# Two heads of an attention pair on separate 64-row halves of the matmul array, guided scores summed from two matmuls

**Profile.** The page is one execution under the profiler, slowest core; times in us unless marked ns, Lnnn a source line. Parts: engine busy times, 40 slices in busy tenths (PEclk is TensorE's granted clock), DMA queues, the critical chain, the costliest instruction groups (busy, mean ns, idle before and its releaser), DMA issues.

```text
span 393.2 us, 6714 instructions
## 1 busy us (share of the span) xinstructions
PE 371.8 (95%) x2234; PEld 254.0 (65%) x2234; DVE 302.9 (77%) x900; ACT 229.3 (58%) x451; POOL 125.5 (32%) x173
## 2 busy tenths in 40 slices
PE   8998999999999999999999999999889899999995
PEld 7666587655665665655665665663445588888884
DVE  2869999987987997997898897893004368999955
ACT  4966344775775775775775685685765836443100
POOL 8577757113203303303303303383493200000000
PEclk9999999999999999999999999999979999999999
DMA  7152540632621521530530648000000000000003
GB/s 214 28 100 37 94 68 4 100 63 36 97 36 30 91 47 24 90 56 12 95 62 5 96 75 319 0 3 4 2 0 3 0 3 0 0 3 0 3 0 107
DMA packets 12907, 19.70 MB, mean 50 GB/s; under 512 B 5492, under 2 KB 8564, under 8 KB 12872
## 3 DMA queue, kind: packets, MB, share of 16 engines
q1 hardware_dynamic: 10328, 18.18, 23.0%
q0 software_dynamic: 1536, 1.07, 1.6%
q10 hardware_dynamic: 1008, 0.02, 0.1%
HBM read 5.26 MB, written 1.05 MB: 16 GB/s over the span
## 4 chain that ended last, share of the span: by engine, by line
PE 68%; DVE 21%; ACT 6%; POOL 3%; issue 2%; DVEq 0%; POOLq 0%; ACTq 0%
PE ps L935 16%; PE ps L961 13%; PE ps L900 12%; DVE ps L1268 12%; PE ps L863 7%; PE ps L765 5%; PE ps L767 5%; PE ps L766 5%; DVE mpart L1261 3%; PE ps L922 2%; ACT pr L713 2%; DVE mpart L1268 2%; PE ps L773 1%; PE ps L847 1%; POOL wu_lo L549 1%
## 5 line engine op out<-in xcount | busy, mean ns | idle before, releaser
L713 ACT ACTIVATE pr<-ps 128x512 f32<-128x512 f32 (+2 forms) x320 | 154.7, 571 | 76.7 <-PE ps L961 75.8
L1268 DVE CUSTOM_DVE_ANT_0 ps<-ps,causal 128x512 f32<-128x512 f32 (+3 forms) x256 | 144.9, 616 | 17.4 <-PE ps L900 16.6
L961 PE MATMUL ps<-q_st,k_st 67*128 67x512 f32 (+7 forms) x384 | 123.4, 366 | 0.3 <-ACT pr L713 0.3
L900 PE MATMUL ps<-k_st,q_st 65*128 65x512 f32 (+7 forms) x384 | 119.3, 364 | 3.4 <-DVE mpart L1268 2.9
L961 PEld LDWEIGHTS ps<-q_st,k_st 67*128 67x128 f32 (+1 forms) x384 | 68.5, 191 | 39.8 <-issue 19.9
L900 PEld LDWEIGHTS ps<-k_st,q_st 115*128 115x128 f32 (+1 forms) x384 | 67.4, 190 | 25.4 <-DVE mpart L1268 15.6
L935 PE MATMUL ps<-pr,vx 128*32 128x512 f32 (+3 forms) x768 | 74.3, 498 | 1.9 <-ACT o_sb L699 1.0
L558 POOL TENSOR_SCALAR_AFFINE_SELECT pr<-pr 128x512 f32<-128x512 f32 x64 | 40.5, 634 | 88.6 <-ACT pr L713 88.3
L1261 DVE TENSOR_REDUCE mpart<-ps 128x1 f32<-128x384 f32 (+2 forms) x96 | 54.9, 596 | 6.8 <-PE ps L900 6.7
L935 PEld LDWEIGHTS ps<-pr,vx 128*32 128x32 f32 x768 | 19.5, 109 | 32.2 <-issue 19.4
L1268 DVE DVE_READ_ACCUMULATOR2_ANT mpart<- 128x1 f32 x256 | 36.2, 141 | 0.0
(11 more groups left out here) (190 smaller groups left out, 495.5 us busy)
## 6 DMA issues: line engine op xcount, KB each, us to landing
q_st<-base_hiq SPq DMA_DIRECT2D x28, 64.0 KB
k_st<-base_hik SPq DMA_DIRECT2D x28, 64.0 KB
q_st<-feat_hiq SPq DMA_DIRECT2D x28, 64.0 KB
k_st<-feat_hik SPq DMA_DIRECT2D x28, 64.0 KB
x_sb<-_attn_hidden_states_dram SPq DMA_DIRECT2D x4, 256.0 KB, 5.1
raw<-in_L_ffn_w_gate_dram SPq DMA_DIRECT2D x1, 1024.0 KB, 4.9
raw<-in_L_ffn_w_up_dram SPq DMA_DIRECT2D x1, 1024.0 KB, 7.1
wd<-in_L_ffn_w_down_dram SPq DMA_DIRECT2D x1, 1024.0 KB, 9.2
```

What stands on the lines that cost most here:

```text
L713: act.activation(pr[:, s % NP, 2 * hh + vs[0]:2 * hh + vs[-1] + 1, d:BANK], src, ACT.Exp, scale=SCALE).then_inc(exp_done, 1)
L900: mm = pe.matmul(ps[:, slot, at:at + n], q_st[b][0:rows, hh, i * P:(i + 1) * P], k_st[b][0:rows, hh, first:first + n], start=(v == v0), st ...
L961: mm = pe.matmul(ps[:, bank, j * width:(j + 1) * width], k_st[b][0:rows, hh, kt * P:(kt + 1) * P], q_st[b][0:rows, hh, q:q + width], start ...
L1268: ins = dve.tensor_tensor_reduce(out=ps[:, slot, at:at + n], in0=ps[:, slot, at:at + n], in1=causal[:, BANK - n:BANK], scale=1.0, scalar=- ...
```

**Timings so far.**

| | us |
|---|---|
| time, median of 3 runs (lowest, highest) | 396.59 (395.32, 397.03) |
| span of the profiled execution | 393.2 |
| PE (TensorE matmul) busy | 371.8 (95%) |
| PEld (weight loads) busy | 254.0 (65%) |
| DVE (VectorE) busy | 302.9 (77%) |
| ACT (ScalarE) busy | 229.3 (58%) |
| POOL (GpSimd) busy | 125.5 (32%) |
| chain that ended last | PE 68%, DVE 21%, ACT 6%, POOL 3% |

**Reference program.**

```python
scores = einsum('bhid,bhjd->bhij', q, k) / sqrt(hd)
splat_attn = (einsum('bhin,bhjn->bhij', amp_b * qg, kg)
              + directional_strength * einsum('bhin,bhjn->bhij', amp_b * qg * qd, kg * kd))
gsa_scores = scores + position_sensitivity * splat_attn
std_out = out_proj(softmax(where(mask, scores, neg)))
gsa_out = out_proj(softmax(where(mask, gsa_scores, neg)))
x = layernorm(x + (1.0 - blend) * std_out + blend * gsa_out)
h = silu(x @ w_gate) * (x @ w_up)        # hidden width 1024
x = layernorm(x + keep_2_largest_of_4(h) @ w_down)
```

**Patch.** Head 0 of a pair now has rows 0 to 63 of `q_st` and `k_st`, head 1 rows 64 to 127, and the second index of these tiles no longer is the head but the part: 0 for q and k, 1 for the features. Each holds 48 rows, and behind them two for the maximum. The plain value of a head is one matmul over part 0. The guided value is two matmuls, of part 0 and of part 1, that add up in one bank. `two_heads` issues them for both heads in turn, for maxima as for scores, and takes two banks at a time. Items of maxima are ordered and dealt out in twos. The rows for the maxima are filled by four DMAs in place of two, and the buffers are prepared by one memset in place of three.

```diff
@@ -41,10 +41,10 @@
     TPG = BANK // P
     SPL = 2 * NS
     assert KC == 2 and SPL == HD and HPC * HD == P and G == 2
-    BASE, FEAT = 0, 67
-    M_ROW, D_ROW = 65, FEAT + 3 * SPL
-    ZERO = 3 * HD
-    PLAIN, GUIDED = M_ROW, D_ROW
+    HEAD_ROWS = P // KC
+    SUM_ROWS = 3 * HD
+    MAX_ROW = SUM_ROWS
+    assert SPL == HD and MAX_ROW + 2 <= HEAD_ROWS
     NB = 3
     NP = 4
     PV_LAG = 2
@@ -68,7 +68,7 @@
...
-        return [(hh, v, d, w) for hh in range(2) for v in ([(0, 1)] if w <= HALF else [(0,), (1,)])]
+        return [(hh, v, d, w) for v in ([(0, 1)] if w <= HALF else [(0,), (1,)]) for hh in range(2)]
...
-        return [("max", p, hh, i, c, v, nv) for tiles in groups for hh in range(KC) for i in tiles
+        return [("max", p, hh, i, c, v, nv) for tiles in groups for i in tiles
                 for c, piece in enumerate(row_pieces(i))
-                for v, nv in (((0, 2),) if max(piece[1], HALF) <= HALF else ((0, 1), (1, 1)))]
+                for v, nv in (((0, 2),) if max(piece[1], HALF) <= HALF else ((0, 1), (1, 1)))
+                for hh in range(KC)]
...
         while sent < len(stream) and run_m - m_start < run_t * total_m / total_t:
-            here.append(stream[sent])
-            run_m += cost_m[sent]
-            sent += 1
+            here += stream[sent:sent + KC]
+            run_m += sum(cost_m[sent:sent + KC])
+            sent += KC
...
-            for dst, src, row in {"bq": ((q_st, base_hi[0], BASE), (q_st, base_hi[0], BASE + HD), (q_st, base_lo[0], BASE + 2 * HD)),
-                                  "bk": ((k_st, base_hi[1], BASE), (k_st, base_lo[1], BASE + HD), (k_st, base_hi[1], BASE + 2 * HD)),
-                                  "fq": ((q_st, feat_hi[0], FEAT), (q_st, feat_hi[0], FEAT + HD), (q_st, feat_lo[0], FEAT + 2 * HD)),
-                                  "fk": ((k_st, feat_hi[1], FEAT), (k_st, feat_lo[1], FEAT + HD), (k_st, feat_hi[1], FEAT + 2 * HD))}[part]:
-                queue.dma_start(dst[b][row:row + HD, hh, cols].bitcast(F32),
+            dst, srcs = {"bq": (q_st, (base_hi[0], base_hi[0], base_lo[0])), "bk": (k_st, (base_hi[1], base_lo[1], base_hi[1])),
+                         "fq": (q_st, (feat_hi[0], feat_hi[0], feat_lo[0])), "fk": (k_st, (feat_hi[1], feat_lo[1], feat_hi[1]))}[part]
+            for n, src in enumerate(srcs):
+                row = HEAD_ROWS * hh + HD * n
+                queue.dma_start(dst[b][row:row + HD, int(part[0] == "f"), cols].bitcast(F32),
                                 src[r:r + HD, c, cols].bitcast(F32)).then_inc(done, 16)
...
-                    if p >= NB:
-                        b = p % NB
-                        sp.dma_start(q_st[b][M_ROW:M_ROW + 2, hh, :].bitcast(F32),
-                                     k_st[b][ZERO:ZERO + 2, hh, :].bitcast(F32)).then_inc(st_loaded[b][hh], 16)
 
...
@@ -467,10 +465,7 @@
         def _(pool):
             def constant_rows(b):
 
-                for n, (tile, rows, value) in enumerate(((q_st[b], slice(0, 128), 0.0), (k_st[b], slice(0, 64), 0.0),
-                                                         (k_st[b], slice(64, 128), 1.0))):
-                    pool.memset(tile[rows].bitcast(F32), value).then_inc(reused[b], 1)
-                    pool.wait_ge(reused[b], n + 1)
+                pool.memset(k_st[b][:].bitcast(F32), 1.0).then_inc(reused[b], 1)
 
             pool.memset(ident[:], 0.0).then_inc(consts, 1)
             pool.wait_ge(consts, 1)
@@ -561,9 +556,11 @@
             def maxima(p):
 
                 pool.wait_ge(ring_free, ring_at[("turn_max", p)] + 1)
-                for row, first in ((M_ROW, 0), (D_ROW, 32)):
-                    pool.dma_start(q_st[p % NB][row:row + 2, :, :].bitcast(F32),
-                                   m_t[first:first + 32, p % 2, :]).then_inc(m_loaded, 16)
+                for part in range(2):
+                    for hh in range(KC):
+                        row, first = HEAD_ROWS * hh + MAX_ROW, 2 * T * (KC * part + hh)
+                        pool.dma_start(q_st[p % NB][row:row + 2, part, :].bitcast(F32),
+                                       m_t[first:first + 2 * T, p % 2, :]).then_inc(m_loaded, 16)
 
             def blend_sum(p, g):
 
@@ -865,45 +862,68 @@
 
...
             seen = []
 
+            def two_heads(outs, v, rows, b, stationary, moving, first):
+
+                mms = []
+                for part in range(v + 1):
+                    for hh, out in enumerate(outs):
+                        at = HEAD_ROWS * hh
+                        mms.append(pe.matmul(out, stationary[b][at:at + rows, part, :][:, first[0]:first[0] + P],
+                                             moving[b][at:at + rows, part, :][:, first[1]:first[1] + first[2]],
+                                             start=(first[3] and part == 0), stop=(part == v), skip_group_check=True))
+                return mms[-KC:]
+
+            def ring_slot(r):
+
+                slot = ring_bank[r]
+                if latest(ring_bank, r, slot):
+                    pe.wait_ge(ring_free, latest(ring_bank, r, slot))
+                else:
+                    prior = latest(A_BANK, len(A_FIRST), slot) - 1
+                    bank_free(pe, A_USES, A_READ, A_ACT, A_DVE, a_act, a_dve, None, prior)
+                return slot
+
+            def maxima_of(it):
+
+                _, p, _, i, c, v0, nv = it
+                b = p % NB
+                r = ring_at[it]
+                assert all(ring[r + hh] == ("max", p, hh, i, c, v0, nv) for hh in range(KC))
+                slots = [ring_slot(r + hh) for hh in range(KC)]
+                if p == 0:
+
+                    for hf in range(i // TPG + 1):
+                        for loaded in [base_in] + [feat_in] * (v0 + nv - 1):
+                            if (loaded, hf) not in seen:
+                                seen.append((loaded, hf))
+                                for hh in range(KC):
+                                    pe.wait_ge(loaded[hf][hh], 16 * 6)
+                elif i == 0 and v0 == 0:
+                    for hh in range(KC):
+                        pe.wait_ge(st_loaded[b][hh], loads(b, p // NB + 1))
+                first, n, _ = row_pieces(i)[c]
+                for v in range(v0, v0 + nv):
+                    at = (v - v0) * max(n, HALF)
+                    mms = two_heads([ps[:, slot, at:at + n] for slot in slots], v, SUM_ROWS, b, q_st, k_st,
+                                    (i * P, first, n, v == v0))
+                for mm in mms:
+                    mm.then_inc(ring_full, 1)
+
             def item(it):
...
                 if it[0] == "max":
-                    _, p, hh, i, c, v0, nv = it
-                    b = p % NB
-                    if p == 0:
-
...
-                    first, n, _ = row_pieces(i)[c]
-                    for v in range(v0, v0 + nv):
-                        at = (v - v0) * max(n, HALF)
-                        rows = (PLAIN, GUIDED)[v]
-                        mm = pe.matmul(ps[:, slot, at:at + n], q_st[b][0:rows, hh, i * P:(i + 1) * P],
-                                       k_st[b][0:rows, hh, first:first + n], start=(v == v0), stop=True,
-                                       skip_group_check=(v > v0))
-                elif it[0] == "turn_max":
+                    if it[2] == 0:
+                        maxima_of(it)
+                    return
+                slot = ring_slot(ring_at[it])
+                if it[0] == "turn_max":
                     p = it[1]
                     pe.wait_ge(rows_ready, p + 1)
-                    mm = pe.transpose(ps[0:64, slot, 0:P], mrow[:].rearrange("p a b h t -> p (a b h t)"), ident[:])
+                    mm = pe.transpose(ps[0:64, slot, 0:P], mrow[:].rearrange("p a h b t -> p (a h b t)"), ident[:])
...
@@ -943,32 +963,33 @@
 
                 p, g, kt = steps[s]
                 b, n = p % NB, parts_by[s] + t
-                hh, vs, d, width = parts[s][t]
-                bank = score_bank[n]
+                _, vs, d, width = parts[s][t]
+                banks = score_bank[n:n + KC]
                 if s % SPP == 0 and t == 0:
 
-                    pe.wait_ge(m_loaded, 32 * (p + 1))
-
-                if latest(score_bank, n, bank):
-                    pe.wait_ge(exp_done, latest(score_bank, n, bank))
-                else:
-                    pe.wait_ge(a_act, A_ACT[-1])
-                    pe.wait_ge(a_dve, A_DVE[-1])
-                if bank < NR:
-                    pe.wait_ge(ring_free, latest(ring_bank, few, bank))
+                    pe.wait_ge(m_loaded, 64 * (p + 1))
+                    pe.wait_ge(reused[b], 1)
+
+                for hh, bank in enumerate(banks):
+                    if latest(score_bank, n + hh, bank):
+                        pe.wait_ge(exp_done, latest(score_bank, n + hh, bank))
+                    else:
+                        pe.wait_ge(a_act, A_ACT[-1])
+                        pe.wait_ge(a_dve, A_DVE[-1])
+                    if bank < NR:
```

(93 more changed lines are left out.)

**Forecast.** TensorE was taken to bound the pair loop from 60 to 250 us, with VectorE setting the pace after the change. Saving 17 us there and some 4 at the loop's end gave 396.6 - 21 = 375.6 us, predicted as 376, range 365 to 391.

**Outcome.** Run time went up by 25.8%.

The changed kernel takes 503.04 us (median of 4 runs, 495.83 to 507.37) against 396.19 us for the kernel before (median of 4, 395.32 to 397.03): slower by about 107 us. Two of the four runs of the changed kernel were in the chip's slow state; the ratio of the fast runs is 1.258, with a 95% interval of 1.252 to 1.264, which is a loss of about 102 us.

The account below looks back on a forecast made before the run.

Parts of the forecast that it names:

- TensorE bounds the loop, VectorE is next: Pair loop, 60 to 250 us: TensorE is the bound, busy 184.3 of 190 us, with VectorE busy 165.3.
- The row halves share the array: Scores and maxima: matmuls on separate row halves run side by side as separate columns do, so four matmul times become three.
- strongest counter-case of the prediction: Scores and maxima: halves don't overlap, 384 more matmuls at 0.316 us add 121 us, about 517 us; 0.11 for slower.
- 61 us less TensorE work: Scores and maxima: TensorE work falls from 242.7 to about 182 us, not all of it on the path.
- Waiting for two banks leaves VectorE and ScalarE some gaps; 190 us become 173: Pair loop, 60 to 250 us: VectorE's work allows 165 us at best; gaps from awaiting two banks make it 173, 17 less.

**Why the prediction was wrong.**

**The main cause.** The largest part of the loss of 107 us comes with the handing over in twos, not with the row halves. With the full-array matmuls of the old kernel and only the new order, dealing and waits the kernel took 455.7 us, 59 us more than before; with the same order of the heads but banks and items taken one at a time it took 398.2 us. In between, on the old matmuls: items in twos with each bank awaited singly 421.6 us, both banks awaited 446.4 us, and maxima rows turned twice as many items later 455.7 us. The changed kernel has the row halves on top, and takes 503.0 us. The single steps are single runs.

| kernel | us | step |
|---|---|---|
| before | 396.2 | |
| + heads in turn | 398.2 | +2 |
| + items dealt in twos | 421.6 | +23 |
| + both banks awaited first | 446.4 | +25 |
| + maxima rows turned later | 455.7 | +9 |
| + row halves (the change) | 503.0 | +47 |

The sizes depend on the order of the steps. The halves alone cost 38 us (433.2 us), and the twos on top of them 70. With the maxima rows turned early the halves cost 24 us (446.4 to 470.3), not 47. By the two lowest runs of the changed kernel (mean 498.0 us) the last step of the table is 42 us.

**How the loss arises.** The profiled span grew by 105 us (393.2 to 498.3). TensorE was idle for 74.0 us of it, where it had been for 21.4, and busy for 424.3 where it had been for 371.8. So one half of the loss is waiting, and the other is busy time. In the busy time the clock has a large part. The mean clock was 0.845, which by its two levels means that 31% of the span, 154 us, ran at 1.2 GHz (8 us before). Four maxima matmuls took 1.05 us there and 0.63 at 2.4 GHz, so by this estimate the clock may account for some 60 us of the loss, less where TensorE wasn't what the others waited for. With the twos on the old matmuls, the same working gives 52 us at the lower level and some 18 of the 59 us.

**"TensorE bounds the loop, VectorE is next": right.** Before the change 512-column matmuls followed each other every 0.23 us without gaps, and TensorE was busy in 145.7 of 150 us.

**"The row halves share the array": right.** Two matmuls on different halves start at the same moment and the next two 0.23 us later, so two cost what one did. The strongest counter-case of the prediction was no overlap and about 517 us. The measured time came near it by accident: that mechanism isn't there. The Trainium skill, "TensorE: Matmul & The Clock Gate", Part 3: Packing small matmuls, says that several matmuls can run at the same time in the same array, each at its own tile position. By the 0.23 us above, the trace agrees.

**"61 us less TensorE work": wrong in size.** The base was wrong: 242.7 us adds up two groups of matmuls that overlap each other, since each record contains a tail (0.39 us recorded against 0.23 from start to start). At least one of the two was under way for only 172.6 us, a quarter of which is 43, not 61. For the same reason a change without overlap would have cost about 86 us (384 matmuls at 172.6 / 768 = 0.225 us) and not 121. That alone doesn't undo the forecast: with a quarter of the 127.8 us that fall into the 190 us, TensorE would have been at about 152 us instead of 135, still under VectorE's 165. What was measured is no saving: 181.9 us, with nearly half of the middle of the loop (46% from 100 to 250 us) at 1.2 GHz. How much of the 43 us would have shown at the full clock no run says. The halves alone, in the old order, made the kernel 38 us slower (433.2 us): matmuls that stand next to each other there often need the same half, and then the extra matmul for the guided values is work that nothing hides.

**"Waiting for two banks leaves VectorE and ScalarE some gaps; 190 us become 173": the step that failed.** The gaps were named and priced at 8 us over the 165 us of VectorE's own work. A pair of scores needs two of three banks, so beside the bank being read only one can be full while TensorE waits. Where ScalarE had run eight exponentials in a row (4.03 us), it runs two and then waits 0.16 to 2.33 us with the twos on the old matmuls; its idle time before the exponentials grew from 76.7 to 169.9 us in the changed kernel. The program gives TensorE one fixed order, so while it waits for a score bank, the maxima behind it wait too, and VectorE, which was to set the pace, stands idle: its idle time before the maxima grew from 24.2 to 116.5 us, nearly all of it ended by the maxima's matmuls. A row of before might have warned: ScalarE was busy for only 125 of 190 us and TensorE hardly ever waited for it, with three banks taken singly. On the old matmuls, awaiting both banks instead of each its own took the kernel from 421.6 to 446.4 us.

**What wasn't thought of: the granted clock.** It was 1.00 in the loop before, and the forecast had no term for its fall. Before it fell in the changed kernel, TensorE had been idle for 3.23 us, waiting for the maxima rows; it then stayed at 1.2 GHz for 13 us of nearly unbroken work. Another fall, at 227 us, had only short waits ahead of it (TensorE busy for 6.84 of 9 us). With the maxima rows turned earlier the kernel took 470.3 us, 33 us less than the median and 26 less than the lowest run of the changed kernel, though TensorE's recorded idle time for them was 15.7 us in all; the same edit on the full-array matmuls saved 9 us. So in these runs the late rows cost more with the halves than without. Adding 140 full-array matmuls (75.8 us busy) moved the changed kernel by only 8 us, to 511.2 us, with the clock up from 0.845 to 0.912 and 17 us given back by the products with the values.

**What wasn't thought of: a constant that changed its meaning.** The turn of the maxima rows counted down once per item and now counts down once per two items. It slid to the boundary between pairs, its DMAs (four instead of two) were issued as the next pair began, and TensorE was idle for them six times, for up to 3.4 us.

**What stays open.** Why the clock falls isn't shown. More idle time goes with it where only the order changed (49.7 us idle and 0.943, against 21.4 and 0.990). But idle time alone doesn't explain it: with the halves alone TensorE was idle for just 17.1 us and the clock was 0.955; and with maxima of 48 rows and scores of 67 in the old order it was 0.60 while TensorE was recorded busy in 150 of 150 us. That run also had a slower alternation of forms, so it doesn't show that few rows are the reason. How each step divides between work, clock and waits isn't settled either, beyond the estimate above. A version with the halves side by side but with banks awaited one by one and items mixed singly wasn't tried.

**What to carry to other kernels.**

When a change hands buffers over in sets, count the sets that fit, not the buffers: of three banks taken singly two can be full beside the one being read, taken in twos only one while the writer waits, and a writer with one fixed order passes the wait on to every reader behind it. Check that constants which count items still count the same thing after items are grouped. And price matmuls from start to start, or by the time in which any of them is under way, never by the sum of groups that overlap; take the clock of the row along, and ask what new idle time will do to it, before an average busy share is turned into a gain.

**What the runs showed of the hardware.**

- Alternating matmuls of 67 and of 48 rows are started every 0.43 us for 512 columns, against 0.23 us when all have 65 to 117 rows (67 and 117 alternate freely in the kernel before) or all 48 or 50. Where a 128-row matmul was put between matmuls of 50 and 48 rows, the starts were 0.43 and 0.42 us apart. With these 0.20 us at each change, and a clock of 0.73 over the span, the kernel with fewer rows and the same instructions went from 396.5 to 608.2 us; the run doesn't part the two. The Trainium skill, "TensorEngine Tiling (Array Packing)", Key Properties, says that changing the tiling mode, unlike changing the tile, drains the TensorE. These gaps agree with it; the trace doesn't show the drain itself.
- A TensorE recorded as busy without a gap can be at 1.2 GHz: 12.86 of 13 us busy at 0.50 in the changed kernel, 150.00 of 150 at 0.60 where matmuls of 67 and 48 rows alternated.
- Row halves overlap whether heads alternate matmul by matmul or two by two: four 512-column matmuls, two on each half, take 0.63 us in both orders.
